# Projecting queries, keys and values once and storing them as float32, in an audio tower kernel

### Which function is being tuned?

```python
def fq_act(x, bits=8):                       # one scale for the whole tensor
    mn = jnp.min(x); mx = jnp.max(x)
    ...
    q = jnp.clip(round(x / scale) + zero, 0.0, qmax)
    return ((q - zero) * scale, scale)
...
qkv = jnp.einsum('bnc,oc->bno', x, fq_weight(w_qkv)) + b_qkv
qkv, _ = fq_act(qkv)
q, _ = fq_act(qkv[:, :, :C])
k, _ = fq_act(qkv[:, :, C:2 * C])
v, _ = fq_act(qkv[:, :, 2 * C:])
...
attn = jnp.einsum('bhnd,bhmd->bhnm', q, k) * attn_scale
attn, kv_scale = fq_act(attn)
```

### What does the change do?

ScalarE copies each projected part from PSUM to SBUF (`raw_qk`, `raw_v`) in the token pass; VectorE takes the extremes from these copies; SyncE stores them to HBM in place of xnT, 768,000 and 192,000 bytes a row in place of 192,000. The quantising pass loads them and no longer projects. On ScalarE, the jobs of back and front are interleaved in turn.

```diff
@@ token pass, SyncE: store(r)
                 sp.wait_ge(h1_done, b + 2)
                 sp.dma_start(io["h1"][b], h1[0:TR, u, :, :]).then_inc(h1_stored[u], 16)
-                sp.wait_ge(xnT_ready, b + 1)
-                sp.dma_start(io["xnT"][b], xnT[0:DH, u, :, :]).then_inc(xnT_stored[u], 16)
+                sp.wait_ge(part_copied, b * 4 + 8)
+                sp.sem_inc(passed, 1)
+                sp.dma_start(io["raw_v"][b], raw_v[0:TR, u]).then_inc(raw_stored[u], 16)
+                sp.dma_start(io["raw_qk"][b], raw_qk[:, u]).then_inc(raw_stored[u], 16)
@@ token pass, TensorE: heads(pair, part) and values
-                        pe.wait_ge(part_done, b * 4 + (part + 1))
+                        pe.wait_ge(part_copied, b * 4 + (part + 1))
@@ token pass, ScalarE: back(r)
-                act.wait_ge(xT_ps, b + 1)
-                act.wait_ge(xnT_stored[u], r.k * 16 + 16)
-                nc.scalar.activation(xnT[0:DH, u, :, :], ps_xT[0:DH, :, 0:S], ACT.Copy).then_inc(xnT_ready, 1)
+                def turned():
+                    act.wait_ge(xT_ps, b + 1)
+                    nc.scalar.activation(xnT[0:DH, u, :, :], ps_xT[0:DH, :, 0:S], ACT.Copy).then_inc(xnT_ready, 1)
+                    act.wait_ge(raw_stored[u], r.k * 32 + 32)
+
+                def copied(n, to, source):
+                    def do():
+                        act.wait_ge(part_ps, b * 4 + (n + 1))
+                        act.wait_ge(part_done, b * 4 + (n + 1))
+                        nc.scalar.activation(to, source, ACT.Copy).then_inc(part_copied, 1)
+                    return do
+
+                return [turned, copied(0, raw_qk[:, u, 0:2], ps_qk[:, 0:2, 0:S]),
+                        copied(1, raw_v[0:TR, u], ps_v[0:TR, :, 0:D]),
+                        copied(2, raw_qk[:, u, 2:4], ps_qk[:, 2:4, 0:S]),
+                        copied(3, raw_qk[:, u, 4:6], ps_qk[:, 4:6, 0:S])]
@@ token pass, VectorE: back(r)
-                    dve.wait_ge(part_ps, b * 4 + (n + 1))
+                    dve.wait_ge(part_copied, b * 4 + (n + 5))
@@ quantising pass, SyncE
-                        sp.wait_ge(qkv_ps, l.b - 1)
+                        sp.wait_ge(v1_done, l.b)
                         sp.sem_inc(passed, 1)
-                    sp.dma_start(xnT[0:DH, l.u, :, :], io["xnT"][l.b]).then_inc(xnT_in[l.u], 16)
+                    sp.dma_start(raw_qk[:, l.u], io["raw_qk"][l.b]).then_inc(raw_in[l.u], 16)
+                    sp.dma_start(raw_v[0:TR, l.u], io["raw_v"][l.b]).then_inc(raw_in[l.u], 16)
@@ quantising pass, TensorE: step
                     if b1 is not None:
                         scores(b1, p)
-                    if a is not None and 1 <= p < 5:
-                        project(a, p - 1)
@@ quantising pass, ScalarE
-                    act.wait_ge(qkv_ps, a.b + 1)
-                    nc.scalar.activation(x1[:], ps_qk[:, :, 0:S], ACT.Identity, scale=inv1, bias=magic[:]).then_inc(x1_done, 1)
+                    act.wait_ge(raw_in[a.u], a.k * 32 + 32)
+                    nc.scalar.activation(x1[:], raw_qk[:, a.u], ACT.Identity, scale=inv1, bias=magic[:]).then_inc(x1_done, 1)
```

More of the change, by code:

```diff
@@ L444, in token_pass @@
         xnT = c.sb("xnT", [DH + 1, 2, 2, S])
+        raw_qk = c.sb("raw_qk", [128, 2, 6, S])
+        raw_v = c.sb("raw_v", [128, 2, 2, D])
         ext = c.sb("ext", [128, 10])
@@ L475, in token_pass @@
         xnT_ready = c.sem("xnT_ready")
-        xnT_stored = [c.sem(f"xnT_stored{u}") for u in range(2)]
+        raw_stored = [c.sem(f"raw_stored{u}") for u in range(2)]
         part_ps = c.sem("part_ps")
+        part_copied = c.sem("part_copied")
         part_done = c.sem("part_done")
@@ L513, in _ @@
                 sp.wait_ge(h1_stored[u], 16 + 8 * B)
-                sp.wait_ge(xnT_stored[u], 16 + 8 * B)
+                sp.wait_ge(raw_stored[u], 32 + 16 * B)
         @block.tensor
@@ L574, in values @@
                 def values():
-                    pe.wait_ge(part_done, b * 4 + 2)
+                    pe.wait_ge(part_copied, b * 4 + 2)
                     project_values(nc, ps_v, keep["wqkv"], xnT[:, u]).then_inc(part_ps, 1)
@@ L591, in _ @@
             for u in range(2):
-                act.sem_inc(xnT_stored[u], 16)
+                act.sem_inc(raw_stored[u], 32)
+            act.sem_inc(part_copied, 4)
             act.wait_ge(inited, 3)
@@ L596, in front @@
                 b, u = r.b, r.u
[L597 to L602, removed]
@@ L603, in front, with squared @@
-                act.wait_ge(mfcc_ps, b + 1)
-                nc.scalar.activation(mfcc[0:MFCC, :], ps_mel[0:MFCC, 1, 0:S], ACT.Copy).then_inc(mfcc_ready, 1)
+                def turned():
+                    act.wait_ge(frT_ps, b + 1)
+                    nc.scalar.activation(frT[:], ps_fr[0:FRAME, 0, 0:S], ACT.Copy).then_inc(frT_ready, 1)
+                def squared():
+                    act.wait_ge(dft_ps, b + 1)
+                    nc.scalar.activation(power[:], ps_fr[0:2 * BINS, 1, 0:S], ACT.Square).then_inc(power_ready, 1)
@@ new lines, in logarithm, with cepstrum @@
+                def logarithm():
+                    act.wait_ge(mel_ps, b + 1)
+                    nc.scalar.activation(logmel[:], ps_mel[0:FILTERS, 0, 0:S], ACT.Ln, bias=tiny[0:FILTERS, :])\
+                        .then_inc(log_ready, 1)
+                def cepstrum():
+                    act.wait_ge(mfcc_ps, b + 1)
+                    nc.scalar.activation(mfcc[0:MFCC, :], ps_mel[0:MFCC, 1, 0:S], ACT.Copy).then_inc(mfcc_ready, 1)
+                return [turned, squared, logarithm, cepstrum]
@@ L612, in step @@
             def step(r, b1, b2):
[L613 to L616, removed]
+                for f, g in zip_longest(back(b2) if b2 is not None else [], front(r) if r is not None else []):
+                    for job in (f, g):
+                        if job is not None:
+                            job()
             act.wait_ge(zeroed, 1)
@@ L669, in back @@
                 chb.start(b * in_back + ahead)
-                for n, (source, p, at) in enumerate(((ps_qk[:, 0:2, 0:S], 128, 0), (ps_v[0:TR, :, 0:D], TR, 2),
-                                                     (ps_qk[:, 2:4, 0:S], 128, 3), (ps_qk[:, 4:6, 0:S], 128, 1))):
+                for n, (source, p, at) in enumerate(((raw_qk[:, u, 0:2], 128, 0), (raw_v[0:TR, u], TR, 2),
+                                                     (raw_qk[:, u, 2:4], 128, 3), (raw_qk[:, u, 4:6], 128, 1))):
                     axes, w = (AX.X, 2) if at == 3 else (AX.XY, 1)
-                    dve.wait_ge(part_ps, b * 4 + (n + 1))
+                    dve.wait_ge(part_copied, b * 4 + (n + 5))
                     chb.of(nc.vector.tensor_reduce(ext[0:p, at:at + w], source, axes, ALU.max))
@@ L708, in quantise_pass @@
         c = Ctx(nc, stack, "quant_")
-        xnT = c.sb("xnT", [DH + 1, 2, 2, S])
+        raw_qk = c.sb("raw_qk", [128, 2, 6, S])
+        raw_v = c.sb("raw_v", [128, 2, 2, D])
         x1 = c.sb("x1", [128, 6, S])
@@ L722, in quantise_pass @@
         extrema = c.sb("extrema", [128, 2])
-        ps_qk = c.ps("ps_qk", [128, 6, 256])
-        ps_v = c.ps("ps_v", [128, 2, 256])
         ps_s = c.ps("ps_s", [128, 2, 2, 2, 256])
         passed = c.sem("passed")
-        inited = c.sem("inited")
-        xnT_in = [c.sem(f"xnT_in{u}") for u in range(2)]
+        raw_in = [c.sem(f"raw_in{u}") for u in range(2)]
         stored = [c.sem(f"stored{u}") for u in range(2)]
         max_stored = [c.sem(f"max_stored{u}") for u in range(2)]
-        qkv_ps = c.sem("qkv_ps")
         x1_done = c.sem("x1_done")
@@ L774, in _ @@
         def _(pe):
[L775 to L787, removed]
             def scores(r, p):
@@ L827, in step @@
                 if a is not None:
-                    act.wait_ge(qkv_ps, a.b + 1)
-                    nc.scalar.activation(x1[:], ps_qk[:, :, 0:S], ACT.Identity, scale=inv1, bias=magic[:]).then_inc(x1_done, 1)
-                    nc.scalar.activation(v1[0:TR], ps_v[0:TR, :, 0:D], ACT.Identity, scale=par(keep, "inv1", TR),
+                    act.wait_ge(raw_in[a.u], a.k * 32 + 32)
+                    nc.scalar.activation(x1[:], raw_qk[:, a.u], ACT.Identity, scale=inv1, bias=magic[:]).then_inc(x1_done, 1)
+                    nc.scalar.activation(v1[0:TR], raw_v[0:TR, a.u], ACT.Identity, scale=par(keep, "inv1", TR),
                                          bias=magic[0:TR, :]).then_inc(v1_done, 1)
@@ L836, in _ @@
         def _(pool):
-            nc.gpsimd.memset(xnT[DH:DH + 1, :, :, :], 1.0).then_inc(inited, 1)
             pool.wait_ge(acc_ready, 1)
@@ L3162, in audio_tower @@
     for name, shape, dt in (
-        ("h1", [B, TR, 2, D], F32), ("xnT", [B, DH, 2, S], F32),
+        ("h1", [B, TR, 2, D], F32), ("raw_qk", [B, 128, 6, S], F32), ("raw_v", [B, TR, 2, D], F32),
         ("qk", [B, 128, 2 * GROUPS, S], BF16), ("v", [B, TR, 2, D], BF16), ("row_max", [B, TR, 2 * HEADS], F32),
```

### What did one profiled run look like?

The page is one execution under the profiler, slowest core; times in us unless marked ns, Lnnn a source line. Parts: engine busy times, 40 slices in busy tenths (PEclk is TensorE's granted clock), DMA queues, the critical chain, the costliest instruction groups (busy, mean ns, idle before and its releaser), DMA issues. The chain is left out here.

```text
span 4862.3 us, 78117 instructions
## 1 busy us (share of the span) xinstructions
PE 3444.7 (71%) x22417; PEld 2449.5 (50%) x22418; DVE 2746.0 (56%) x6196; ACT 1878.4 (39%) x3711; POOL 677.0 (14%) x666
## 2 busy tenths in 40 slices
PE   3997888857888862588888859999737750029940
PEld 2665555533333322355555548888726640029940
DVE  3666888888999986477777632222146527002222
ACT  1111222218888862255555425555312210015520
POOL 1000000000000000023233210000047400230024
PEclk9998555555555555699999979999967655559975
DMA  2111111110011002322222221111244331321134
GB/s 82 47 44 36 38 34 35 34 35 27 28 33 33 28 28 84 136 68 71 73 72 72 63 48 47 48 47 48 38 118 123 109 89 75 50 65 49 51 90 134
DMA packets 334105, 295.38 MB, mean 61 GB/s; under 512 B 152769, under 2 KB 303984, under 8 KB 333381
## 3 DMA queue, kind: packets, MB, share of 16 engines
q1 hardware_dynamic: 292277, 244.05, 17.3%
q0 software_dynamic: 36864, 37.31, 3.2%
q10 hardware_dynamic: 4880, 13.03, 0.7%
HBM read 159.51 MB, written 133.97 MB: 60 GB/s over the span
## 5 line engine op out<-in xcount | busy, mean ns | idle before, releaser
L2340 PE MATMUL experts_ps_o<-weights_w,experts_gT 128*128 x2424 | 447.6, 335 | 0.0
L2380 ACT ACTIVATE experts_gT<-experts_ps_h,experts_w1s 128x128 f32<-128x128 f32 x1212 | 335.3, 375 | 288.8 <-PE experts_ps_h L2331 288.8
L2340 PEld LDWEIGHTS experts_ps_o<-weights_w,experts_gT 128*128 128x128 f32 x2424 | 388.3, 190 | 24.4
L2446 DVE TENSOR_TENSOR experts_out<-experts_ps_o,weights_b 128x192 f32<-128x192 f32 x202 | 72.3, 358 | 570.5 <-PE experts_ps_o L2340 570.5
L2441 DVE COPY experts_w1s<-weights_w 128x1158 f32 x202 | 154.6, 765 | 377.4 <-ACT experts_gT L2380 192.4
L2373 ACT ACTIVATE experts_xT<-experts_ps_x,weights_gb 128x128 f32<-128x128 f32 x404 | 163.3, 455 | 515.0 <-PE experts_ps_x L2317 515.0
L1942 DVE TENSOR_REDUCE fattn_top<-fattn_ps_s 125x4 f32<-125x1000 f32 x192 | 230.5, 1201 | 161.0 <-PE fattn_ps_s L1641 158.3
L2327 PE MATMUL experts_ps_h<-experts_xT,experts_w1s 128*128 128x128 f32 x2424 | 308.5, 277 | 0.0
L1818 ACT ACTIVATE fattn_pT<-fattn_ps_t 125x1000 f32<-125x1000 f32 x192 | 192.9, 1004 | 252.7 <-PE fattn_ps_t L1649 252.6
L2327 PEld LDWEIGHTS experts_ps_h<-experts_xT,experts_w1s 128*128 128x128 f32 x2424 | 289.0, 193 | 0.6
L870 DVE TENSOR_REDUCE quant_row_max<-quant_ps_s 125x4 f32<-125x1000 f32 x192 | 229.6, 1196 | 70.8 <-PE quant_ps_s L796 70.8
(11 more groups left out here) (427 smaller groups left out, 7365.3 us busy)
## 6 DMA issues: line engine op xcount, KB each, us to landing
experts_x<-slotted SPq DMA_DIRECT2D x202, 96.0 KB, 1.9
slot_out<-experts_out SPq DMA_DIRECT2D x202, 96.0 KB, 1.6
qk<-quant_qk SPq DMA_DIRECT2D x32, 375.0 KB
isoft_qk<-qk SPq DMA_DIRECT2D x32, 375.0 KB
hxl<-fattn_ax SPq DMA_DIRECT2D x32, 375.0 KB
fattn_cx<-hxl SPq DMA_DIRECT2D x32, 375.0 KB
weights_w<-in_w SPq DMA_DIRECT2D x16, 579.0 KB, 12.5
weights_w<-in_w SPq DMA_DIRECT2D x16, 576.0 KB, 13.4
```

The source lines that it names most:

```text
L2340: last = nc.tensor.matmul(ps_o[:, r.u, 0:D], gT[:, r.u, i, :], w2[:, bass.ds(e, 1), i, :].squeeze(1), start=(i == 0), stop=(i == HC - 1))
L2380: last = nc.scalar.activation(gT[:, r.u, i, :], ps_h[:, r.u, i % 2, at:at + SLOTS], ACT.Gelu, bias=w1s[:, r.u, W1_BIAS + i:W1_BIAS + i + 1])
```

### How fast was the old version?

| | |
|---|---|
| time, median of 3 | 4861.14 us (4858.63 to 4865.66) |
| the profiled execution | 4864.32 us, span 4862.3 us |
| TensorE busy over the span | 3444.7 us (71%) |
| VectorE busy | 2746.0 us (56%) |
| ScalarE busy | 1878.4 us (39%) |
| token pass, 80 to 432 us: TensorE, VectorE, ScalarE busy | 324.89, 230.89, 64.00 of 352 us |
| quantising pass, 432 to 1050 us: TensorE, VectorE, ScalarE busy | 524.70, 510.96, 149.66 of 618 us |
| data moved by DMA | 295.38 MB |

### What happened to the run time?

Change in run time: +3.8%.

The change made the kernel slower: 5047.17 us, median of four (5040.41 to 5053.72), against 4863.40 us for the kernel before measured beside it (4858.63 to 4868.04). The ratio is 1.0378, 95% interval 1.036 to 1.0396. The profiled execution took 5047.62 us, its span is 5045.7 us.

A forecast was written before the change was run, and what follows sets the result against it. VectorE paces the quantising pass; in the token pass TensorE, setting the pace before, would stop for late frames in a loop through SyncE's order. 4861 + 246 - 77 = 5030 us, 8 in 10 between 4940 and 5190.

The forecast's parts named there:

- The quantising pass gains 77 us, two waits of VectorE a row: Quantising pass: removing projections ends VectorE's waits for scores, 1.26 and 1.15 us a row; 32 times 2.41 gives 77 us.
- The copies fit beside TensorE, the larger loads behind a row of prefetch: Token pass: copies fit on mostly idle ScalarE beside TensorE; quantising pass: a full row of prefetch hides the larger load.
- The frames come late, and a row of the token pass becomes a loop of 18.5 us, 246 us more in all: Token pass: frames leave after copies and raw stores, TensorE stops; 18.5 us a row, 7.7 more, 246 us in 32 rows.
- work with its slower clock: Token pass row: 9.5 us from transposes to last projection, plus likeliest 2 us for lost clock.
- copy and handover: Token pass row: after the last projection, an estimated 1 us for copy and handover.
- issues: Token pass row: an estimated 1 us for SyncE's three issues.
- issue to use of the frames: Token pass row: 3.5 us to drain 960,000 bytes of raw stores, then about 1.5 us landing of the frames.
- Drain of the raw stores 3.5 us and landing 1.5 us: Token pass: 960,000 bytes ahead of the frames drain at 275 GB/s in 3.5 us; the frames land in about 1.5 us.
- The clock adds 1 to 4 us a row, likeliest 2: Token pass: pauses of this length cost TensorE clock, adding 1 to 4 us a row, likeliest 2.
- Half of 9.5 us of work at half speed: Token pass: at most half of the work between pauses goes at half speed, the basis for adding 1 to 4 us.
- the pass with waits of about 2.4 us at a clock of 0.50: Quantising pass before the change: about 2.4 us of waits a row at clock 0.50, taken as sign that pauses cost clock.
- The strongest way to the other side: Token pass: frames still land before their transposes, a row stays 10.8 us, total about 4784 us; faster by over 0.2%: 0.06.

### Why was the prediction right?

The forecast was 5030 us, slower, as the sum of a loss in the token pass and a gain in the quantising pass. Measured were 5047.2 us. The main cause of the outcome is the order of SyncE's instructions in the token pass: the load of the next frames stands behind a wait for the copies of a row and behind that row's raw stores, and TensorE stood 6.9 us a row until the frames came. With the load of frames moved ahead of the wait, and everything else of the change kept, the kernel took 4781.1 us, 1.6% faster than before; with a wait for the extremes of all parts put ahead of that load in the kernel before, and nothing else changed, it took 5044.5 us.

- **The quantising pass gains 77 us, two waits of VectorE a row.** Right. From the first to the last minimum of the scores it took 607.8 us before (463.4 to 1071.2) and 531.3 after (712.1 to 1243.4): 76.5 us less. VectorE's busy share rose from 85% to 98%. Another 10 us came at the pass's start, which the sum left out: from the token pass's last extremes to the first minimum it took 38.2 us before and 28.2 after. Before, the first row's projections ran from 439.5 to 449.4 ahead of its quantisation, and the second row's stood ahead of the first scores.
- **The copies fit beside TensorE, the larger loads behind a row of prefetch.** Right. With the load of frames moved ahead of the wait the token pass ends as early as before (last extremes at 424.7 us against 425.2) with all copies in it and DMA at 118 GB/s, and in the quantising pass of the change VectorE shows no wait for data within its rows.
- **The frames come late, and a row of the token pass becomes a loop of 18.5 us, 246 us more in all.** Right in the mechanism, a little small in size. The last transposes came 256.5 us later (655.2 against 398.7). That loss falls in the 29 rows that stop, 8.8 us each, so that a row takes 19.6 us and not 10.7. The forecast took 7.7 us in all 32 rows, and the three rows too many made up for most of what each lacks. The terms, for one row read in the timeline (302.00 to 321.88, 19.9 us): work with its slower clock 11.9 us, forecast 9.5 and 2; copy and handover 0.8, forecast 1 (the last projection's end at 313.86 to the first store at 314.64); issues 1.4, forecast 1 (314.64 to 316.07); issue to use of the frames 5.8, forecast 5.0 (316.07 to 321.88).
- **Drain of the raw stores 3.5 us and landing 1.5 us.** The step that was sized worst: over all rows that stop the two took 6.3 us and not 5.0. No row stood behind the 1.5 us of landing. In a run in which SyncE still waited for the copies, but issued the load ahead of the raw stores (4902.3 us), the frames took 2.8 to 3.4 us from issue to use, 3.2 on average (with the stores right behind them in the queue). So it is the landing that was too small, by about half, and the stores ahead in the queue add 3.1 us on average, near the 3.5. The Trainium skill, "DMA: Bandwidth & Descriptors", section on queues, rings and completion order, says that one DMA engine consumes the descriptors of a ring in ring order; that agrees with the trace, where the same load takes 3.1 us longer behind the raw stores than ahead of them.
- **The clock adds 1 to 4 us a row, likeliest 2.** Near. Of the 256.5 us the stops are 199.7; 56.8 us are left, 2.0 us in each of the 29 rows. In the row read above, from its transposes to the end of its last projection, it was 2.3 us (11.86 after, 9.55 before). The same matmuls, from the first projection to that of the filters, took 6.50 us where they took 3.61, at a granted clock of 0.50 (1.2 GHz) up to 308.5 where it was 1.00 (2.4 GHz): 2.9 us more. What follows them is as long as before (4.92 and 4.93 us), and 0.6 us comes back at the row's beginning, where TensorE no longer waits for ScalarE's copy of xnT, which now runs during the stop. So in this row the clock is the whole of the slower work; the other rows were not taken apart in this way. The Trainium skill, "TensorE: Matmul & The Clock Gate", Part 1, says that a gate passes half or all of the clock by how busy the engine has lately been; the trace agrees, with 0.50 right after a stop and 1.00 from 308.5 on in that row. Two points of the forecast's reasoning were loose. Half of 9.5 us of work at half speed adds 4.75 us and not 4. And the pass with waits of about 2.4 us at a clock of 0.50 was a rough guide: with the load ahead of the raw stores TensorE stood 2.7 us a row, and the mean clock of the token pass was 0.85.
- **What was not foreseen in the sum:** some 11 us between the end of the quantising pass (+172.2) and the end of the span (+183.4), in passes whose code is the same. Against the kernel before, this rest is +13.8 us with the load ahead of the wait, +2.4 us with the load between the wait and the stores, and -4.7 us with the wait alone moved in the kernel before. Among the three kernels that have the change it spreads from +2.4 to +13.8 us, so no run shows it to be the change's, and its cause stays open.

That the total came within 17 us is in part luck: the token pass lost 13 us more than forecast and the later passes 11 us that were not in the sum, while the quantising pass gained 10 us more.

The strongest way to the other side, 4784 us if the frames still land before their transposes, is what came out with the load of frames moved ahead of the wait: 4781.1 us.

### What carries over to other kernels?

An engine that issues both loads and stores in one program order ties each load to the waits of the stores ahead of it: before a store is made to wait for something later, look which load comes next and when that is needed. A prefetch belongs ahead of the wait for the store. Its place in the queue counts where it is issued late: ahead of the raw stores the frames came 3.1 us sooner than behind them, while with 9.2 to 9.6 us from issue to use a place behind the stores of the row before cost nothing. A stop of TensorE costs more than its length where the clock falls in it: here 6.9 us of stop came with about 2.0 us more of slower work.

### What did the runs show of the hardware?

The issue of a DMA by SyncE takes longer when large stores have just gone out. In the kernel before, the issue of the store of h1 takes 0.32 us in the median; in the changed kernel, where it follows both raw stores and the frames, it is 1.58 us, and with the load of frames sent ahead of the wait it is that load's issue, second after the raw stores, that takes 1.38 us in the median. In that run the store of h1 is the first behind the raw stores and takes 0.27 us. With the longer issue TensorE still did not stop for frames there; why it takes longer was not tried.

A load of 100,000 bytes of frames, issued just ahead of the raw stores, took 3.2 us on average from issue to use; behind 192,000 bytes of xnT it took 3.7 us, and behind the 960,000 bytes of raw stores 6.3 us. The profile's page of the kernel before has 1.9 us from issue to landing for loads of 96 KB in the expert layers.
